# Second self attention: two banks for turned probabilities, one shared bank, and a new order of the work

## What was changed

The two rotating shared banks become one, and the bank that comes free becomes a second one for turned probabilities. A product into the shared bank now waits for the copy of the user directly before it. TensorE's order in a tick is now: back projection of quad n - 4, turn 0, first half of the sums, turn 1, scores, second half of the sums, skewed keys (split off from the scores), keys, turns 2 and 3, weighted sum, the once a sequence products, position rows, queries. ScalarE's and VectorE's lists are reordered to match and the buffer `o` of outputs gets a second copy.

```diff
@@ -1879,10 +1879,9 @@
         E, wT = sc.sb("E", [P, 8, NT, S]), sc.sb("wT", [P, 12, NT, S])
         sr, srT = sc.sb("sums", [P, 8, NT, BW]), sc.sb("sumsT", [P, 4, S])
         top, rs = sc.sb("top", [P, 2, 4, NT]), sc.sb("one_by_sum", [P, 2, NT, 4])
-        R, o, oT = sc.sb("outT", [P, 2, S]), sc.sb("o", [P, NT, D]), sc.sb("oT", [P, DC, S])
+        R, o, oT = sc.sb("outT", [P, 2, S]), sc.sb("o", [P, 2, NT, D]), sc.sb("oT", [P, DC, S])
         score = [sc.ps(f"score{i}") for i in range(4)]
-        turn, avb = sc.ps("turned"), sc.ps("outT_sums")
-        misc = [sc.ps(f"misc{i}") for i in range(2)]
+        turn, avb, misc = [sc.ps(f"turned{i}") for i in range(2)], sc.ps("outT_sums"), sc.ps("misc")
         L = Norms(nc, sc)
         (s_xT, s_xTs, s_xpb, s_V, s_Vs, s_KX, s_kxm, s_kx, s_QX, s_qxm, s_qx, s_row, s_rowd, s_sc, s_ttr, s_max, s_exp, s_tr, s_wT, s_srT, s_srTs,
          s_av, s_R, s_back, s_rs, s_o, s_oT, s_oTs, s_proj, s_z, s_y) = (sc.sem(n) for n in (
@@ -1896,23 +1895,21 @@
         def uses(n):
 
             listed = []
-            if (s := seq(n - 8)) is not None:
-                listed.append(("oT", s, 0))
             if quad(n - 4):
                 listed.append(("back", n - 4, 0))
+            if quad(n - 3):
+                listed += [("srT", n - 3, 0), ("srT", n - 3, 1)]
             if quad(n + 5):
                 listed.append(("KX", n + 5, 0))
-            for kind, offset in (("V", -1), ("proj", 9), ("xT", -6)):
+            for kind, offset in (("oT", 8), ("V", -1), ("proj", 9), ("xT", -6)):
                 if (s := seq(n - offset)) is not None:
                     listed.append((kind, s, 0))
             if quad(n + 5):
                 listed.append(("QX", n + 5, 0))
-            if quad(n - 3):
-                listed += [("srT", n - 3, 0), ("srT", n - 3, 1)]
             return listed
 
         dealt = [u for n in ticks for u in uses(n)]
-        place = {u: (misc[i % 2], dealt[i - 2] if i >= 2 else None) for i, u in enumerate(dealt)}
+        place = {u: (misc, dealt[i - 1] if i >= 1 else None) for i, u in enumerate(dealt)}
 
         def sync(sp):
 
...
             def scores(m):
-                q = m % 4
                 pe.wait_ge(s_qx, m + 1)
                 pe.wait_ge(s_rowd, 4 * min(m + 4, NQ))
                 if m + 3 >= NQ:
@@ -2056,11 +2052,13 @@
                         nc.tensor.matmul(score[a][:, t * S:(t + 1) * S], QX[r, m % 6, t, :], KX[r, m % 6, t, :], start=(t == 0), stop=False)
                 pe.wait_ge(s_bk[(m // 2) % 2], 16 * NG * (m // 4 + 1))
                 for a in range(4):
-                    h = 4 * q + a
+                    h = 4 * (m % 4) + a
                     nc.tensor.matmul(score[a][0:32, S + 96:S + 128], bk[:, 0, h, 128:160], ident[:, 96:128], start=False, stop=False)
                     nc.tensor.matmul(score[a][96:128, 128:160], bk[:, 1, h, 0:32], ident[:, 0:32], start=False, stop=False)
+
+            def skewed_keys(m):
                 for a in range(4):
-                    h = 4 * q + a
+                    h = 4 * (m % 4) + a
                     for t in range(NT):
                         ins = nc.tensor.matmul(score[a][:, t * S + t * P:t * S + (t + 1) * P], bk[:, t, h, 32 * t:32 * t + P], ident[:, :],
                                                start=False, stop=(t == NT - 1))
@@ -2068,11 +2066,11 @@
 
             def turn_probs(m, a):
                 pe.wait_ge(s_exp, 4 * m + a + 1)
-                if 4 * m + a:
-                    pe.wait_ge(s_wT, 4 * m + a)
+                if 4 * m + a >= 2:
+                    pe.wait_ge(s_wT, 4 * m + a - 1)
                 for jt in range(NT):
                     for t in range(NT):
-                        ins = nc.tensor.transpose(turn[:, jt * S + t * P:jt * S + (t + 1) * P], E[:, 4 * (m % 2) + a, t, jt * P:(jt + 1) * P], ident[:, :])
+                        ins = nc.tensor.transpose(turn[a % 2][:, jt * S + t * P:jt * S + (t + 1) * P], E[:, 4 * (m % 2) + a, t, jt * P:(jt + 1) * P], ident[:, :])
                 ins.then_inc(s_tr, 1)
...
             for n in ticks:
                 todo = {kind: [u for u in uses(n) if u[0] == kind] for kind in ("oT", "back", "KX", "V", "proj", "xT", "QX", "srT")}
-                for kind in ("oT", "back"):
+                for use in todo["back"]:
+                    shared(use)
+                if quad(n - 1):
+                    turn_probs(n - 1, 0)
+                for use in todo["srT"][0:1]:
+                    shared(use)
+                if quad(n - 1):
+                    turn_probs(n - 1, 1)
+                if quad(n):
+                    scores(n)
+                for use in todo["srT"][1:2]:
+                    shared(use)
+                if quad(n):
+                    skewed_keys(n)
+                for use in todo["KX"]:
+                    shared(use)
+                if quad(n - 1):
+                    turn_probs(n - 1, 2)
+                    turn_probs(n - 1, 3)
+                if quad(n - 3):
+                    weighted(n - 3)
+                for kind in ("oT", "V", "proj", "xT"):
                     for use in todo[kind]:
                         shared(use)
-                if quad(n):
-                    scores(n)
-                if quad(n - 1):
-                    turn_probs(n - 1, 0)
-                for kind in ("KX", "V", "proj", "xT"):
-                    for use in todo[kind]:
-                        shared(use)
-                if quad(n - 1):
-                    turn_probs(n - 1, 1)
                 if quad(n + 4):
                     position_rows(n + 4)
-                if quad(n - 1):
-                    turn_probs(n - 1, 2)
                 for use in todo["QX"]:
                     shared(use)
-                if quad(n - 1):
-                    turn_probs(n - 1, 3)
-                for use in todo["srT"]:
-                    shared(use)
-                if quad(n - 3):
-                    weighted(n - 3)
 
         def scalar(act):
 
...
             for n in ticks:
+                if quad(n - 1):
+                    copy_turned(n - 1, 0)
+                    copy_turned(n - 1, 1)
+                if quad(n):
+                    probs(n, 0)
+                    probs(n, 1)
+                if quad(n - 1):
+                    copy_turned(n - 1, 2)
+                    copy_turned(n - 1, 3)
+                if quad(n):
+                    probs(n, 2)
+                    probs(n, 3)
                 if (s := seq(n - 8)) is not None:
                     act.wait_ge(s_oT, s + 1)
                     if s >= 1:
                         act.wait_ge(s_proj, s)
...
-                if quad(n):
-                    probs(n, 0)
-                    probs(n, 1)
-                if quad(n - 1):
-                    copy_turned(n - 1, 0)
-                if quad(n):
-                    probs(n, 2)
-                    probs(n, 3)
+                    nc.scalar.copy(oT[:, :, :], misc[:, :].rearrange("p (c k) -> p c k", c=DC)).then_inc(s_oTs, 1)
                 if (s := seq(n + 1)) is not None:
                     act.wait_ge(s_V, s + 1)
                     if s >= 2:
                         act.wait_ge(s_av, 4 * (s - 1))
...
-                if quad(n - 1):
-                    copy_turned(n - 1, 1)
+                    nc.scalar.copy(xT[:, s % 2, :, :], misc[:, :].rearrange("p (c k) -> p c k", c=DC)).then_inc(s_xTs, 1)
                 if quad(n + 4):
                     copy_rows(n + 4)
-                if quad(n - 1):
-                    copy_turned(n - 1, 2)
-                    copy_turned(n - 1, 3)
 
         def vector(dve):
 
@@ -2218,49 +2219,55 @@
                     m = n - 4
                     s, q = m // 4, m % 4
                     dve.wait_ge(s_back, m + 1)
...
-                    if q == 0 and s >= 1:
-                        dve.wait_ge(s_oT, s)
-                    nc.vector.tensor_tensor(o[:, :, 64 * q:64 * q + 64].rearrange("p t (a d) -> p t a d", a=4), bank[:, :, :, 0:16],
+                    if q == 0 and s >= 2:
+                        dve.wait_ge(s_oT, s - 1)
+                    nc.vector.tensor_tensor(o[:, s % 2, :, 64 * q:64 * q + 64].rearrange("p t (a d) -> p t a d", a=4), bank[:, :, :, 0:16],
                                             rs[:, m % 2, :, :].unsqueeze(3).broadcast_to([P, NT, 4, DK]), ALU.mult).then_inc(s_o, 1)
+                if quad(n - 3):
+                    m = n - 3
+                    for j in range(2):
+                        dve.wait_ge(s_srT, 2 * m + j + 1)
+                        if m >= 1:
+                            dve.wait_ge(s_av, m)
+                        nc.vector.tensor_copy(srT[:, 2 * j:2 * j + 2, :], misc[:, :].rearrange("p (k i) -> p k i", k=2)).then_inc(s_srTs, 1)
                 if quad(n):
                     maxima(n, 0)
-                    for a in range(1, 4):
-                        maxima(n, a)
-                        negate(n, a - 1)
-                    negate(n, 3)
```

(71 more changed lines are left out.)

## The program it belongs to

```python
def _L1_attn_ref(x, w_qkv, w_proj, b_proj, rpe_q_table, rpe_k_table, rpe_v_table):
    ...
    qkv = (x @ w_qkv.T).reshape(B, N, 3, H, hd).transpose(2, 0, 3, 1, 4)
    q, k, v = (qkv[0] * scale, qkv[1], qkv[2])
    attn = jnp.einsum('bhid,bhjd->bhij', q, k)
    rp = _rp_bucket(N)
    idx = rp[None, None]
    qL = jnp.einsum('bhid,hdm->bhim', q, rpe_k_table)
    attn = attn + jnp.take_along_axis(qL, idx, axis=-1)
    kL = jnp.einsum('bhjd,hdm->bhjm', k * scale, rpe_q_table)
    attn = attn + jnp.swapaxes(jnp.take_along_axis(kL, idx, axis=-1), 2, 3)
    attn = jax.nn.softmax(attn, axis=-1)
    out = jnp.einsum('bhij,bhjd->bhid', attn, v)
    a_t = attn.transpose(2, 3, 0, 1)
    S = jax.vmap(lambda a, seg: jax.ops.segment_sum(a, seg, num_segments=NUM_BUCKETS))(a_t, rp)
    out = out + jnp.einsum('inbh,hnd->bhid', S, rpe_v_table)
    x_out = out.transpose(0, 2, 1, 3).reshape(B, N, C)
    return x_out @ w_proj.T + b_proj
...
x = _layernorm(x + _L1_attn_ref(x, L1_attn_w_qkv, ...), axis=-1)
```

## Where the time went without the edit

| what | us |
|---|---|
| median of 3 runs | 6308.42 (6307.63 to 6320.32) |
| the profiled execution: time, span | 6307.13, 6305.4 |
| TensorE matmul busy, whole span | 5451.3 (86%) |
| VectorE / ScalarE / GpSimd busy | 2946.4 / 2994.6 / 1693.0 |
| exponentials of the stage, L2143: busy, idle before | 218.1, 423.2 |
| turns of the stage, L2075: busy, idle before | 162.8, 107.6 |
| first and last start of a turn (L2075) | 2775.5, 3805.5 |

### Profiler output for the unedited kernel

The page is one execution under the profiler, slowest core; times in us unless marked ns, Lnnn a source line. Parts: engine busy times, 40 slices in busy tenths (PEclk is TensorE's granted clock), DMA queues, the critical chain, the costliest instruction groups (busy, mean ns, idle before and its releaser), DMA issues. The chain is left out here.

```text
span 6305.4 us, 116778 instructions
## 1 busy us (share of the span) xinstructions
PE 5451.3 (86%) x40900; PEld 4228.7 (67%) x40900; DVE 2946.4 (47%) x12708; ACT 2994.6 (47%) x7018; POOL 1693.0 (27%) x2043
## 2 busy tenths in 40 slices
PE   5999999969959999568888876999995888999999
PEld 3677777755547777456776764766773445888887
DVE  3766666735623443234444434777774444211111
ACT  2777777735633333134544443777773445222222
POOL 2666666641214443311112110222222000000000
PEclk6999999979979999789999998999997999999999
DMA  0000000000121111157777762222222000000000
GB/s 25 5 8 8 8 8 8 5 24 27 35 57 31 33 38 31 41 127 168 169 170 169 171 145 79 88 90 85 87 86 94 15 18 21 17 15 11 16 16 6
DMA packets 620482, 355.10 MB, mean 56 GB/s; under 512 B 260911, under 2 KB 610303, under 8 KB 619904
## 3 DMA queue, kind: packets, MB, share of 16 engines
q1 hardware_dynamic: 619904, 347.63, 21.5%
HBM read 220.01 MB, written 127.50 MB: 55 GB/s over the span
## 5 line engine op out<-in xcount | busy, mean ns | idle before, releaser
L2917 ACT ACTIVATE ff_E<-ff_scores,ff_b1T 128x256 f32<-128x256 f32 x384 | 161.2, 471 | 646.1 <-PE ff_scores L2843 646.1
L2552 ACT ACTIVATE xa_E<-xa_E,xa_neg_max 128x256 f32<-128x256 f32 x1024 | 436.8, 501 | 61.2 <-DVE xa_neg_max L2625 61.2
L2143 ACT ACTIVATE sa_E<-sa_E,sa_top 128x256 f32<-128x256 f32 x512 | 218.1, 498 | 423.2 <-DVE sa_top L2214 423.2
L2621 DVE CUSTOM_DVE_ANT_0 xa_E<-xa_scores,xa_mask 128x256 f32<-128x256 f32 x1024 | 373.1, 420 | 82.9 <-PE xa_scores L2486 81.9
L663 ACT ACTIVATE sa_probs<-sa_scores,sa_minus_top 128x64 f32<-128x64 f32 x1536 | 386.3, 342 | 0.2
L2843 PE MATMUL ff_scores<-ff_mlaT,ff_w 128*128 128x256 f32 x1536 | 355.1, 381 | 3.2 <-DMA ff_mlaT<-ff_mla_turned 3.2
L2843 PEld LDWEIGHTS ff_scores<-ff_mlaT,ff_w 128*128 128x128 f32 x1536 | 293.7, 191 | 43.7 <-issue 3.2
L2474 PE MATMUL xa_turned<-xa_ident,xa_E 128*128 128x128 f32 x2048 | 293.1, 280 | 23.0 <-DVE xa_wT L2608 10.4
L2865 PE MATMUL ff_scoresT<-ff_w,ff_E 128*128 128x256 f32 x1376 | 312.0, 380 | 0.0
L461 POOL TENSOR_TENSOR sa_kept<-sa_probs,sa_chosen 128x512 f32<-128x512 f32 x192 | 244.4, 1273 | 211.5 <-ACT sa_probs L663 201.7
L763 DVE MATCH_REPLACE8 sa_chosen<-sa_top,sa_scores 128x64 f32<-128x64 f32 x1536 | 300.7, 208 | 0.3 <-issue 0.2
(11 more groups left out here) (499 smaller groups left out, 14118.0 us busy)
## 6 DMA issues: line engine op xcount, KB each, us to landing
xa_mask<-in_mask_Bx16xSxS_ff_dram SPq DMA_DIRECT2D x256, 256.0 KB, 3.0
rpe_q_rows<-sa_rows_out SPq DMA_DIRECT2D x64, 512.0 KB, 3.3
rpe_k_rows<-sa_rows_out SPq DMA_DIRECT2D x64, 512.0 KB, 5.1
sa_sums<-rpe_sums SPq DMA_DIRECT2D x64, 512.0 KB, 4.8
sa_bq<-rpe_q_rows SPq DMA_DIRECT2D x192, 94.0 KB, 4.2
sa_bk<-rpe_k_rows SPq DMA_DIRECT2D x192, 94.0 KB, 4.1
rpe_sums<-sa_E SPq DMA_DIRECT2D x384, 47.0 KB, 2.2
ff_x<-act SPq DMA_DIRECT2D x48, 256.0 KB, 3.1
```

The source lines that it names most:

```text
L2143: ins = nc.scalar.activation(E[:, 4 * (m % 2) + a, t, :], E[:, 4 * (m % 2) + a, t, :], ACT.Exp, bias=top[:, m % 2, a, t:t + 1])
L2552: ins = nc.scalar.activation(e, e, ACT.Exp, bias=ntop[:, n % 4, i, t:t + 1], scale=1.0)
L2621: nc.vector.tensor_tensor_reduce(out=E[:, n % 6, t, :], in0=s_bank[n % 3][:, t * S:(t + 1) * S], in1=mask[:, g % 4, i, t, :], scale=1.0, s ...
```

## A guess before measuring

TensorE's stream and its holes bound the second self attention: 3.1 us of idle less 1.3 left gains 1.8 us a group, times 60 is 108 us, less some 6 us for the fill: 6206 us, between 6180 and 6245.

## Measured

Change in run time: -1.8%.

The changed kernel takes 6197.67 us (median of 4 runs, 6196.06 to 6205.08) against 6311.77 us before (median of 4): ratio 0.982, interval 0.9803 to 0.9837, 114 us less. The profiled execution took 6197.95 us, its span is 6196.2 us.

The account below looks back on a forecast made before the run.

Parts of the forecast that it names:

- What bounds the stage: Second self attention: TensorE's stream and its holes bound it, about 13.5 us of work in a group's 16.5 us.
- The sum: Second self attention, per group: 3.1 us of TensorE idle before, 1.3 us left, 1.8 us gained, times 60 is 108 us.
- The fill: Start of the stage, where keys and queries alternate on one bank: gives back some 6 us.
- The hole of 0.33 us inside the scores: TensorE hole within the scores, about 0.33 us per group, partly hidden, said to stay after the change.
- the 1.67 us of waits for copies: Per group, TensorE's hole for the copy that frees the only bank of turned probabilities, 99.9 / 60 us.
- The two holes of the single shared bank: New holes: back projection behind the query product, about 0.63 us; between back projection and first sums, about 0.15 us.
- the products made once a sequence: Ticks with a sequence's output, values or input: add perhaps 0.2 us of holes.
- Two turn banks remove the wait for copies: At the turns of probabilities: two banks, with other work between turns, remove the 1.67 us hole per group.
- Sums ahead of their use: Before the weighted sum: sums turned before the scores, half a group ahead of use, remove 0.98 us per group.
- The back projection at the next tick's start: Back projection moved to the next group's start: removes the 0.48 us wait for the own-head product.
- The way to slower: Group's start: late sums from a fuller DMA queue cost some 2.2 us against 1.8 saved, 6330 us; chance of slower 0.03.

## Afterwards

### Why the prediction was right, and where it credited the wrong part

The main cause of the 114 us: TensorE bounds the second self attention, and the new order of its work fills the holes in which it stood idle. A group of four heads (a tick) went from 16.47 to 14.53 us in the steady part of the stage with the same 13.5 us of TensorE work in it; the holes, in which TensorE stands idle, went from 3.0 to 1.0 us. With the new order on the old banks (one for turned probabilities, two shared) the kernel took 6198.4 us, as the full change did (6197.7 us); with the new banks in the old order it took 6355.4 us against 6313.7 us before. So the order is the cause, and the exchange of banks adds nothing to the total that can be measured, and costs 42 us without it. The order here is TensorE's list with the lists of ScalarE and VectorE that follow it and a second copy of the output buffer; these were not tried apart.

- **What bounds the stage.** Said: TensorE's stream and its holes, not the DMA queue or another engine. Right. Moving only the turned sums ahead, which takes away one hole of 0.98 us, gave 60 us, 0.93 us in each steady tick, and placing the weighted sum ahead of the last turn as well gave 88 us more, with the DMA engines busy for 0.89 of the time.
- **The sum.** Said: holes of 3.1 us, 1.3 us left, 1.8 us for each of 60 ticks. Measured: 3.0, 1.0 and 1.94 us; 114 us in all for the 102 forecast (6197.7 us for 6206, range 6180 to 6245). From the first to the last scores, 63 steps, the kernel gained 1021.8 - 898.4 = 123.4 us, where the forecast had 108 us. The fill, from the first keys product to the first scores, gave back 44.9 - 38.3 = 6.6 us, forecast 6; 3.8 us of it are waits of keys, queries and values for each other's copies, and the rest was not taken apart. Two slips of the sum partly cancel. The hole of 0.33 us inside the scores was left out of the 3.1 us as hidden, but counted in the 1.3 us that remain; it is in the list of the weight load (20.1 us in 60 waits) and not among the waits of the matmuls, before or after, so that what remains is 1.0 us by the forecast's own terms, as measured. The holes before were put a little high: the 1.67 us of waits for copies took in the last ticks of the stage, where one wait runs to 2.2 us; from 2800 to 3680 they are 80.7 us in 53.4 ticks, 1.5 us a tick. The two holes of the single shared bank came at 0.52 and 0.19 us for 0.63 and 0.15, and the products made once a sequence cost waits of 0.2 to 0.4 us in three ticks of four.
- **Two turn banks remove the wait for copies.** The waits went, but this step named the wrong owner. 99.9 us of waits stood against the copies out of the single turn bank, so the bank looked like the shortage. In the trace before, the last turn waited 0.93 us for the copy of the turn ahead of it. That turn ended at 3265.39, but ScalarE began to copy it only at 3266.41, 1.02 us later, right behind four row copies that had held it for 2.08 us. Begun at 3265.39, a copy of 0.66 us would have ended at 3266.05, before the products that stood between the two turns (1.06 us from 3265.22). So about the whole of this wait, by an estimate from these rows, was ScalarE's place in line:

```profile
3264.49 2.08 ACT L2158 COPY sa_rows_out<-sa_score 128x512 f32<-128x512 f32 x4
...
3264.76 0.63 PE L2075 MATMUL sa_turned<-sa_ident,sa_E 128*128 128x128 f32 x4 [0.33 <-ACT sa_wT L2150]
...
3266.41 0.66 ACT L2150 COPY sa_wT<-sa_turned 128x512 f32<-128x512 f32 x1
...
3267.21 0.63 PE L2075 MATMUL sa_turned<-sa_ident,sa_E 128*128 128x128 f32 x4 [0.93 <-ACT sa_wT L2150]
```

With the new order and the old banks, waits for copies remained at about 1.2 us a tick, and yet the tick was 14.58 us for 14.53, because two shared banks avoid the 0.52 and 0.19 us of holes, and the waits at the products made once a sequence, that the single one brings. The second turn bank removes one set of holes and the missing shared bank makes another of nearly the same size. Only if the shared bank stays single is the second turn bank worth much: without it the changed kernel took 6259.0 us.

- **Sums ahead of their use.** Said: removes 0.98 us a tick, though the list named it issue. Right: with this alone the kernel took 6253.8 us.
- **The back projection at the next tick's start** no longer waits for the own-head product (two such waits are left), but waits 0.52 us for the copy of the queries, which precede it, where 0.63 us was said. With two shared banks that wait is absent.
- **The way to slower,** late sums from a fuller DMA queue, hardly occurs: the DMA share rose to 0.86, more than the 0.84 forecast, and late sums cost 1.7 us in two waits.

The Trainium skill, "Perfetto Trace Analysis", section "Optimization Strategy", says that the same bubble repeating on the engine that should be saturated can mean too few buffers in SBUF or PSUM. With a single shared bank these runs agree: the second turn bank is then worth 61 us. But the repeated bubble ahead of the turns, 1.5 us a tick, did not need a bank: the old banks in the new order lost nothing against the new ones. The same section's advice to make what a gap waits for start sooner is what these runs bear out: 60 us for the sums, 88 us for the weighted sum.

How the order's 115 us divide beyond the 60 us of the sums, among the turns' places and the weighted sum's, was not taken apart, as the kernel with the weighted sum placed between the last two turns has another order than that of the change. That kernel, with the sums and the weighted sum moved and the old banks, took 6165.5 us, 32 us less than the whole change; its waits for copies of turns are 0.7 us a tick (39.7 us from 2800 to 3620), and it has no other of size.

### What to carry to other kernels

Where one engine runs a fixed list and waits for short copies, first move ready work between a product and the consumer of its copy, and only then trade buffers: the order alone gave the whole 114 us, the trade of a shared PSUM bank for a dedicated one nothing, and two moves of ready work on the old banks gave 150 us (6165.5 us for 6315.4). When a buffer is taken from a shared pool, list which neighbours in the order now share one; each pair costs its copy, 0.5 to 0.8 us here, unless other work stands between. A wait listed against a buffer's copy may be the copying engine's place in line, so look at what that engine did just before the copy.

### What the runs showed of the hardware

TensorE's granted clock fell from its upper level, 2.4 GHz, to the lower, 1.2 GHz, again and again without any long pause. With the new banks in the old order, in steady ticks of 17.07 us with 2.93 us of holes and no listed wait of TensorE over 0.83 us, the granted clock was 0.97 in most stretches of 50 us, while the kernel before, with 2.99 us of holes in ticks of 16.47 us, kept 1.00 in each stretch of 200 us from 2850 to 3650. In 11 of 46 ticks the first block of the weighted sum took 1.08 us or so instead of 0.64; each time the engine had just stood idle for 0.79 and 0.83 us with one block of 0.65 us between. The other 35 ticks have the same two pauses and no fall, so the pauses alone do not bring it about. A fall cost 1.26 us, some 0.3 us a tick; together with the 0.28 us by which two separate blocks of turned sums (0.66 us each) show more busy time than one of 1.04 us, this is most of the 0.66 us by which the work of a tick rose. So where the holes stand seems to matter beside their sum; that two lie close together is the difference seen in the two traces, and was not tried by itself. The Trainium skill, "TensorE: Matmul & The Clock Gate", section "A second HAM failure mode: psum-queue depth-cycling", describes a kernel whose TensorE idles briefly and often between groups of matmuls so that its clock swings between the two levels. By that account short holes can cost clock; this trace agrees, with 0.97, and the kernel before, at 1.00, shows that as much idle time in other places need not.

The eighth PSUM bank was worth the same 61 us in either of two places, as the second turn bank or as the second shared one.
